# Three of four masks of a tile group on ScalarE, a new order of tiles in the loop, and the last groups' masks on VectorE

## The edit

In the loop, VectorE makes the mask of tile 0 and ScalarE those of tiles 1, 2 and 3, each a call of its own between counts. For the last three groups VectorE makes all four, and ScalarE none. The flags that say whether a tile needs repair are fetched behind the first candidates; tiles are selected in the order 0, 2, 1, 3; evictions, selections and candidates are interleaved anew on VectorE, and counts and exponentials on ScalarE; on TensorE `scores(s, 3)` comes behind `values_of(s - 3, 0)`. In the expert layer the bias matmuls take three bf16 parts of b1 (made on GpSimd by the new `bias_parts`) stacked by rows in place of one f32 operand, and are issued behind the experts' matmuls, not ahead of them.

```diff
+ND = [1] * (NG - 3) + [G] * 3            # masks of a group on VectorE
+        def masked(g, k):
+            if k < ND[g]:
+                return s_msk, sum(ND[:g]) + k + 1
+            return s_mska, sum(G - n for n in ND[:g]) + k - ND[g] + 1
...
+            def bias_parts():                                   # GpSimd
+                part = lambda r: (b1_parts[r:r + NE, :, :], b1_rows[r:r + NE, :, :])
+                pool.wait_ge(s_ew, 16 * 7)
+                pool.memset(b1_parts[0:KB, :, :], 0.0)
+                pool.drain()
+                for r in range(0, 96, 32):
+                    for i in range(r // 32 + 1):
+                        if i > 0:
+                            pool.tensor_tensor(part(r)[1], part(r)[1], part(r)[0], ALU.subtract)
+                            pool.drain()
+                        pool.tensor_copy(*part(r))
+                        pool.drain()
+                pool.drain().then_inc(s_b1, 1)
...
-            def masks(g):                                       # ScalarE
+            def mask(g, k):
                 act.wait_ge(s_cut, g + 1)
                 if g >= 1:
-                    act.wait_ge(s_x, 2 * g * XN)
+                    act.wait_ge(s_x, (2 * (g - 1) + k // QT + 1) * XN)
...
-                for k in range(QT, G):
-                    act.activation(drop[k], S_at(g, k), ACT.Relu, bias=cut[:, col(k - QT)],
-                                   scale=-STEEP).then_inc(s_mska, 1)
+                act.activation(drop[k], S_at(g, k), ACT.Relu, bias=cut[:, col(k - 1)],
+                               scale=-STEEP).then_inc(s_mska, 1)
...
                 counts(s - 1, 0, 1)                             # ScalarE, the loop
                 if s >= 4:
                     copy_parts(s - 4, 1)
-                counts(s - 1, 1, 0)
-                counts(s - 1, 1, 1)
-                if s >= 3:
-                    exps(s - 3, 0, 3)
-                    masks(s - 3)
+                mask(s - 3, 1)
+                count(s - 1, 1, 0)
+                exps(s - 3, 0, 3)
+                count(s - 1, 1, 1)
+                count(s - 1, 1, 2)
+                exps(s - 3, 3, 6)
+                mask(s - 3, 2)
+                mask(s - 3, 3)
                 if s >= 4:
                     heads_out(s - 4, 1)
+                count(s - 1, 1, 3)
+                exps(s - 3, 6, 9)
                 counts(s - 1, 2, 0)
-                exps(s - 3, 3, 6), exps(s - 3, 6, 9)
-                counts(s - 1, 2, 1)
-                exps(s - 3, 9, 12), copy_parts(s - 3, 0), exps(s - 3, 12, 14), heads_out(s - 3, 0)
+                exps(s - 3, 9, 12)
+                count(s - 1, 2, 2)
+                exps(s - 3, 12, 14)
+                copy_parts(s - 3, 0)
+                count(s - 1, 2, 3)
+                heads_out(s - 3, 0)
...
-                if j == 0:                                      # TensorE, ahead of the exponentials' scores
-                    pe.wait_ge((s_msk, s_mska)[h], (g + 1) * QT)
+                if j == 0:
+                    for k in range(h * QT, h * QT + QT):
+                        pe.wait_ge(*masked(g, k))
...
                 scores(s, 2)                                    # TensorE, the loop
-                exps(s - 3, 6, 9)
-                scores(s, 3)
-                exps(s - 3, 9, 12), values_of(s - 3, 0), add_parts(s - 3, 0), exps(s - 3, 12, 14)
+                exps(s - 3, 6, 12)
+                values_of(s - 3, 0)
+                scores(s, 3)
+                exps(s - 3, 12, 14)
+                add_parts(s - 3, 0)
...
-                select(s - 2, 0), candidates(0), select(s - 2, 1), candidates(1)   # VectorE, the loop
-                fetch(s - 3), select(s - 2, 2), verify(s - 3), cuts(s - 3)
-                mask(s - 3, 0), mask(s - 3, 1)
-                evict(s, 0), candidates(2), evict(s, 1), select(s - 2, 3), candidates(3)
-                evict(s, 2), order(s - 2), evict(s, 3)
+                select(s - 2, 0), candidates(0)
+                fetch(s - 3), select(s - 2, 2), verify(s - 3), cuts(s - 3)
+                mask(s - 3, 0)
+                evict(s, 0), candidates(2), select(s - 2, 1), evict(s, 1), candidates(1)
+                select(s - 2, 3), evict(s, 2), candidates(3), order(s - 2), evict(s, 3)
...
             verify(g - 2)                                       # VectorE, behind the loop
-            cuts(g - 2)
-            for k in range(QT):
+            for k in range(G):
                 mask(g - 2, k)                                  # and so for g - 1 and g
-            candidates(2)
-            dve.wait_ge(s_mska, QT * (NG - 2))
...
-                    pe.matmul(ps_up(h, c), b1_at(c), oneT[h], start=(c % 2 == 0), stop=False)
+                    mm = pe.matmul(ps_up(h, c), b1_at(c), oneT_b[h], start=False, stop=(c % 2 == 1))
```

More of the change, by code:

```diff
@@ L102, in build @@
         found, early, full, tied = (sb(n, [P, G]) for n in ("found", "early", "full", "tied"))
-        cut = sb("cut", [P, QT])
+        cut = sb("cut", [P, G - 1])
         low, over = (sb(n, [P, G]) for n in ("low", "over"))
@@ L213, in build @@
         rz, emx = each(QT * H), each(QT)
-        est, elog, eone = (tiles(each(QT * n)) for n in (6, NE, NE))
+        est, elog = (tiles(each(QT * n)) for n in (6, NE))
+        eone_all = carve(B * QT * 3 * 32 // 2, BF16)
+        eone = [eone_all[:, b * QT * 96:(b + 1) * QT * 96].rearrange("p (t n) -> p t n", t=QT) for b in range(B)]
         eag_all = carve(B * QT * 2).rearrange("p (b t s) -> p b t s", b=B, t=QT)
@@ L238, in w1_at @@
                     V_all[:, NE + e // 3, e % 3 * P:e % 3 * P + P])
+        b1_rows = V_all[:, KC - 2:KC, 0:NI // 2]
+        b1_parts = V_all[:, KC - 2:KC, NI // 2:NI // 2 + NI // 4].bitcast(BF16)
+        assert NI // 2 + NI // 4 <= (B - 1) * H * VD
+        KB = 64 + NE
         def b1_at(c):
[L242 to L248, removed]
+            return b1_parts[0:KB, c // 2, c % 2 * P:c % 2 * P + P]
+        oneT_b = [kst_flat[0:KB, b * T:b * T + T] for b in range(B)]
+        assert B * T <= 4 * NK
         s_const = sem("s_const")
@@ L318, in build @@
         s_epb = sem("s_epb")
+        s_ez = sem("s_ez")
+        s_b1 = sem("s_b1")
+        s_bi = sem("s_bi")
         s_hn = sem("s_hn")
@@ L493, in first_layer @@
                                  W1[e:e + n, :, 3 * P:].rearrange("e d n -> d e n")).then_inc(s_ew, 16)
-                sp.dma_start(V_all[0:NE, KC - 2, 0:3 * P], b1[:, 0:3 * P]).then_inc(s_ew, 16)
-                sp.dma_start(V_all[0:NE, KC - 1, 0:P], b1[:, 3 * P:]).then_inc(s_ew, 16)
+                for r in range(0, 96, 32):
+                    sp.dma_start(b1_rows[r:r + NE, :, :], b1.rearrange("e (c n) -> e c n", c=2)).then_inc(s_ew, 16)
             for s in range(NG):
@@ L512, in _ @@
                     key_rows(3)
-            sp.wait_ge(s_msk, QT * (NG - 2))
-            sp.wait_ge(s_mska, QT * (NG - 2))
+            sp.wait_ge(*masked(NG - 4, G - 1))
+            sp.wait_ge(*masked(NG - 3, G - 1))
             for b in range(B):
@@ L520, in _ @@
             highest(NG - 1)
-            sp.wait_ge(s_msk, QT * (NG - 1))
-            sp.wait_ge(s_mska, QT * (NG - 1))
+            sp.wait_ge(*masked(NG - 2, G - 1))
             sp.dma_start(wfs, Wf.rearrange("(c p) d -> p c d", p=P)).then_inc(s_wf, 16)
-            sp.wait_ge(s_msk, QT * NG)
-            sp.wait_ge(s_mska, QT * NG)
+            sp.wait_ge(*masked(NG - 1, G - 1))
             for dst, src in ((bfb, bf), (gab, gamma), (beb, beta)):
@@ L664, in shifted @@
                                        vec.unsqueeze(1).broadcast_to([P, QT, D]), ALU.add).then_inc(s_ads, 1)
+            def bias_parts():
[3 more added lines that the diff above has]
+                pool.drain()
+                for r in range(0, 96, 32):
+                    for i in range(r // 32 + 1):
[5 more added lines that the diff above has]
+                pool.drain().then_inc(s_b1, 1)
             def query_parts(b):
@@ L734, in _ @@
             pool.memset(c_half, -0.5)
+            pool.memset(eone_all, 0.0).then_inc(s_ez, 1)
             third_step(g, 0)
@@ L742, in _ @@
             judge(g - 1)
+            bias_parts()
             judge(g)
@@ L852, in choice_T @@
                 act.wait_ge(s_ot, h + 1)
-                act.activation(oneT_b[h], ps_chain(h)[0:NE, :], ACT.Copy)
-                act.activation(oneT[h], ps_chain(h)[0:NE, :], ACT.Copy).then_inc(s_oc, 1)
+                act.activation(oneT_b[h], ps_chain(h)[0:KB, :], ACT.Copy, scale=-1.0).then_inc(s_oc, 1)
             def gelu(h):
-                act.wait_ge(s_xu, NP * (h + 1))
+                act.wait_ge(s_bi, h + 1)
                 for c in range(NI // P):
@@ L900, in _ @@
                     copy_parts(s - 4, 1)
-                counts(s - 1, 1, 0)
-                counts(s - 1, 1, 1)
-                if s >= 3:
-                    exps(s - 3, 0, 3)
-                    masks(s - 3)
+                mask(s - 3, 1)
[6 more added lines that the diff above has]
```

(116 more changed lines are left out.)

## What the kernel has to compute

```python
Q, K, V = (heads(layernorm(x) @ Wq.T + bq), heads(ctx @ Wk.T + bk), heads(ctx @ Wv.T + bv))
scores = einsum('bhqd,bhkd->bhqk', Q, K) / sqrt(8)
topk_scores, topk_idx = top_k(scores, 1601 // 2)
attn = zeros_like(scores).at[..., topk_idx].set(softmax(topk_scores))
x = x + concat_heads(attn @ V) @ Wo.T + bo
...
h = layernorm(x)
expert = argmax(h @ Wr.T)                               # one of 8 for each token
inter = sum over e of (expert == e) * gelu(h @ W1[e] + b1[e])
out = x + layernorm(inter @ Wf + bf + h) * gamma + beta
```

## Baseline

| | |
|---|---|
| time, median of 3 | 1320.68 us |
| the profiled execution's own time | 1321.7 us |
| its span | 1319.9 us |
| VectorE busy | 1084.1 us, 82% |
| ScalarE busy | 995.0 us, 75% |
| TensorE matmuls busy | 914.8 us, 69% |
| GpSimd busy | 578.3 us, 44% |
| mean granted TensorE clock | 0.641 of full speed |

### Its profile

How to read it: one execution, slowest core, us unless ns; L and a number is a source line. 1 busy time by engine, 2 the same in 40 slices (tenths; PEclk the granted TensorE clock), 3 DMA queues, 4 the chain that set the end, 5 groups by cost and what they waited for, 6 DMA issues and landing times.

```text
span 1319.9 us, 21151 instructions
## 1 busy us (share of the span) xinstructions
PE 914.8 (69%) x6024; PEld 576.9 (44%) x6024; DVE 1084.1 (82%) x3253; ACT 995.0 (75%) x1465; POOL 578.3 (44%) x1529
## 2 busy tenths in 40 slices
PE   6764277666666676777777666666767777578897
PEld 5542144334444444444444444444443444346676
DVE  4546999999999999999999999999999999876023
ACT  1353788998888888888888989999888888743410
POOL 3054644444444445545554444454455555430102
PEclk8866556666666656555565666556565555668899
DMA  5342011111111111111111111111111113100000
GB/s 175 108 155 76 4 17 18 17 18 18 18 17 18 17 19 17 17 18 17 15 15 15 20 15 18 18 17 18 18 17 18 17 12 79 18 2 9 7 0 16
DMA packets 74004, 37.30 MB, mean 28 GB/s; under 512 B 44653, under 2 KB 67202, under 8 KB 73866
## 3 DMA queue, kind: packets, MB, share of 16 engines
q1 hardware_dynamic: 73866, 35.78, 14.0%
HBM read 27.88 MB, written 7.87 MB: 27 GB/s over the span
## 4 chain that ended last, share of the span: by engine, by line
DVE 54%; PE 21%; issue 12%; ACT 5%; DVEq 5%; POOLq 1%; DMA 1%; POOL 1%; SPq 1%; ACTq 0%
DVE y L1496 13%; DVE cand L1502 12%; DVE arena L1690 12%; PE ps L1066 4%; DVE drop L1719 4%; PE ps L1069 4%; PE ps L1118 3%; DVE top L1510 3%; PE ps L1192 3%; DVE cand L1517 3%; ACT signs L801 3%; PE ps L1093 2%; DVE hits L1530 2%; PE ps L1084 2%; DVE hits L1532 1%
## 5 line engine op out<-in xcount | busy, mean ns | idle before, releaser
L801 ACT ACTIVATE signs<-arena,trial 128x1601 int8<-128x1601 f32 x384 | 620.9, 1627 | 27.1 <-DVE arena L1690 18.3
L1066 PE MATMUL ps<-qst,kst 74*128 74x256 bf16 (+1 forms) x832 | 319.5, 390 | 247.9 <-DVE drop L1719 193.6
L1069 PE MATMUL ps<-ident_b,drop 128*128 128x128 bf16 (+1 forms) x1664 | 322.6, 296 | 0.0
L814 ACT ACTIVATE arena<-ps 128x512 f32<-128x512 f32 (+1 forms) x448 | 228.4, 564 | 92.8 <-PE ps L1069 92.0
L1502 DVE MAX8 cand<-y 128x8 f32<-128x228 f32 (+1 forms) x896 | 280.0, 384 | 10.2
L1690 DVE TENSOR_SCALAR_CACHE_REDUCE arena<-ps,shift 128x1601 f32<-128x1601 f32 x128 | 240.5, 1879 | 36.6 <-PE ps L1118 30.2
L1069 PEld LDWEIGHTS ps<-ident_b,drop 128*128 128x128 bf16 (+1 forms) x1664 | 231.7, 139 | 45.2
L1066 PEld LDWEIGHTS ps<-qst,kst 74*128 74x128 bf16 (+1 forms) x832 | 116.6, 140 | 307.0 <-DMA qst<-tops 124.2
L1496 DVE SCALAR_TENSOR_TENSOR y<-arena,reach 128x1601 f32<-128x1601 f32 x128 | 242.2, 1892 | 2.4
L1118 PE MATMUL ps<-kst,qst 72*128 72x512 bf16 (+1 forms) x512 | 170.9, 479 | 46.7 <-DVE arena L1690 44.0
L1084 PE MATMUL ps<-arena,V_all 128*9 128x256 f32 (+1 forms) x1664 | 191.2, 547 | 0.0
(11 more groups left out here) (212 smaller groups left out, 1175.1 us busy)
## 6 DMA issues: line engine op xcount, KB each, us to landing
kst<-k_parts SPq DMA_DIRECT2D x192, 75.0 KB
k_parts<-arena SPq DMA_DIRECT2D x12, 400.2 KB, 3.1
arena<-in_ctxT SPq DMA_DIRECT2D x4, 800.5 KB, 6.3
arena<-in_ctx SPq DMA_DIRECT2D x4, 768.0 KB
qst<-q_parts SPq DMA_DIRECT2D x192, 12.0 KB
qst<-tops SPq DMA_DIRECT2D x128, 0.5 KB
V_all<-in_W SPq DMA_DIRECT2D x1, 1536.0 KB
q_parts<-drop SPq DMA_DIRECT2D x18, 64.0 KB, 1.6
```

What stands on the lines that cost most here:

```text
L801: act.activation(signs[:, k, :], S_at(g, k), ACT.Sign, bias=trial[:, col(t)], scale=-1.0, accum_out=sgn[r % 2][:, col(t)]).then_inc(s_cnt[ ...
L814: act.activation(PT[h][0:m, XC * j:XC * j + n, :], ps_x(x)[0:m, 0:n * L].rearrange("p (c q) -> p c q", c=n), ACT.Exp).then_inc(s_exp, 1)
L1066: pe.matmul(ps_x(x)[0:m, q:q + L], kst[0:3 * PART + 2, n % HR, c * P:c * P + m], qst[0:3 * PART + 2, n % HR, :], start=True, stop=False)
L1069: mm = pe.matmul(ps_x(x)[0:m, q + t * P:q + t * P + P], drop[h * QT + t][:, c * P:c * P + m], ident_b[:], start=False, stop=(t == QT - 1))
```

## On the chip

Slower: a run takes 2.7% more time than it did.

The kernel after takes 1355.9 us (median of 4 runs, 1351.59 to 1361.01) against 1320.3 us: slower, with a ratio of 1.0272 (95% interval 1.0233 to 1.0310). The forecast was 1275 us, in a range of 1256 to 1302.

A forecast was written before the change was run, and what follows sets the result against it. The prediction took VectorE as the loop's limit, ScalarE close behind. A turn of about 32.5 us gains 38 us over 29 turns, and 8 us come behind the loop: 1320.7 - 38 - 8 = about 1275 us, range 1256 to 1302.

The forecast's parts named there:

- VectorE's saving of 2.0 us a turn: Loop: VectorE loses one mask (1.0 us) and its 1.03 us wait for tile 1's scores; alone could turn in 31.8 us.
- ScalarE's work, 1.6 us more a turn: Loop: ScalarE gets one mask more, 1.6 us, and is busy for 31.4 us a turn instead of 29.84.
- that ScalarE's waits would mostly go behind its counts: Loop: counts between exponentials cover part of ScalarE's waits; 0.7 us charged for mutual waiting; about 32.5 us a turn.
- The new wait that was named: Loop: first exponentials likely wait for tile 1's mask from ScalarE, which has one count meanwhile; no separate size given.
- The way to the other side: Loop: ScalarE keeps 4 us of waits, turns in 35.4 us, about 1359 us total; slower by over 0.2% given 0.08.
- Behind the loop, 8 us: After the loop: VectorE masks no longer wait for ScalarE, bf16 bias costs well under half; estimated gain 8 us.

## Review

### Why the prediction was wrong

The main cause of the measured outcome is that in the new order the flags, which say whether a tile needs repair, come too late. The change leaves GpSimd's order in the loop as it was: GpSimd judges a group (makes its flags) only behind the third step, which waits for ScalarE's last count of the next group. But the change puts that count last in ScalarE's turn, so GpSimd judges 5 us after VectorE's ordering, the other thing it needs, is done. And ScalarE now comes for the values of the second head 6.6 us after that count. TensorE's list has the sum of the flags ahead of that matmul, so the way from the count over GpSimd and TensorE to the values takes 10.7 us, and ScalarE stands for 4.1 us in each turn. With the judging moved ahead of that third step, and nothing else altered, the kernel took 1259.5 us and not 1355.9. The same move in the kernel before gained nothing (1321.7 us against 1319.3).

**VectorE's saving of 2.0 us a turn, half of it a mask and half a wait, to 31.8 us: right in its first half.** The mask of 1.0 us left VectorE. The wait of 1.03 us for tile 1's scores only fell to 0.7 us, and a wait of 2.5 us for the flags came beside it. VectorE did not set the turn. It does when the flags are early: there both waits were gone, the turn was 32.16 us, and giving the mask back to VectorE cost 22 us (1281.5 against 1259.5).

**ScalarE's work, 1.6 us more a turn: right, and nearly all of it was paid.** With tile 1's mask back on VectorE and the flags late, the kernel took 1319.2 us: the third mask costs 36.7 us of 1355.9 there. A turn is 35.50 us with it and 34.11 without.

**The step that failed: that ScalarE's waits would mostly go behind its counts, with 0.7 us charged for two busy engines waiting on each other, and so 32.5 us a turn.** The waits that were there did go: those for the exponentials' matmuls (29.0 us in 14 turns became 2.3) and the one for the values' matmul of the first head (2.21 us in the turn of before, none after). But the 0.7 us had to hold whatever the new order would add, and it added 4.1 us of waiting at the copy of the second head's values, which had not waited before. So the sum of ScalarE's waits was 3.9 us a turn before and 4.2 after, and the turn 35.50 us, 3.0 more than forecast. With only that matmul put ahead of the sum of the flags, the kernel took 1323.8 us, and ScalarE waited for 2.7 us a turn elsewhere, at the thresholds that VectorE makes once it has fetched the flags. The change also fetches the flags earlier, and no term of the forecast asked who makes them and when. The rest of the mechanism was sound: with early flags the turn was 32.16 us.

**The new wait that was named, the first exponentials for ScalarE's mask of tile 1: small.** ScalarE's waits for the exponentials' matmuls are 0.2 us a turn, with late and with early flags.

**The way to the other side, that ScalarE keeps its waits: right in its number, and in part by luck.** It said that ScalarE becomes the limit because it keeps its 4 us of waits beside 31.4 us of work, for 35.4 us a turn and 1359 us. Measured were 35.50 us and 1355.9 us. ScalarE's work plus its waits was indeed the turn. But it did not keep those waits: they went, and others of the same size came in their place. A slowdown had been given 8 chances in 100.

**Behind the loop, 8 us: of the right size.** From the loop's last eviction to the end were 190.8 us before and 180.8 after. The bias matmuls, forecast at well under half of their cost, went from 12.0 to 4.4 us, but how the 10 us part between them and VectorE's masks was not tried.

### What to carry to other kernels

When a loop is rewoven, write down for each engine not only its work but the chain that feeds each thing it asks for early, with the engine and the instruction where that chain starts, and see how much work lies between; here a chain of 10.7 us began 6.6 us ahead of the engine that needed its end, and in the old order the engine came 12.5 us after the same start. A wait has to be removed by name, and the new order has to be searched for new ones: that the old waits are covered says nothing of those that it makes. If the engine that gets more work has as much idle time as before, the turn is its work plus that idle time, and the move of a mask that is worth 22 us with the chain repaired costs 37 us without. Look at the slow, small engine between the large ones, and at what stands ahead of an instruction in its engine's list.

### What the runs showed of the hardware

A small GpSimd instruction that comes up while VectorE selects lasts until the selection is done. In the kernel after, a pair of them (L633) took 2.22 us where it began 0.2 us after the start of a selection of 1.88 us, and 0.67 us elsewhere in the same turn; in the kernel with the flags fetched behind the selection, one of them took 1.69 us beside a selection, against about 0.25. The selection reads two operands in SBUF (the memory next to the engines). The Trainium skill, in "SBUF — State Buffer", section "Who interferes with whom", says that a VectorE instruction with two SBUF inputs contends with a GpSimd instruction that reads SBUF. The trace agrees, with 1.4 to 1.6 us added to one of them. What was not expected is the price: when the later fetch laid the selection over the judging, with 1.4 us of such blocking on the chain of the flags, a turn was 1.54 us longer and the kernel 48 us (1355.9 to 1403.5). That edit also uncovered 1.2 us of issue on VectorE, so the 48 us are those of the edit; the copy's wait, up by 1.53 us, is on the flags' side. How much of the 35.50 us turn of the kernel after is due to the block of its third step, 1.55 us, was not tried by itself. Such a block is left in the kernel with early flags too: there the last but one of the judging's instructions took 1.65 us and not 0.20, and ScalarE still waited 0.8 us a turn at the copy behind the flags. What its removal would bring was not tried.
